# A cross-attention's softmax shifts kept in float16 and turned by a product with an identity

## The chip, the cores and the metric

The kernel runs on one core of one Trainium2 chip. The metric is device time in microseconds (us), from launch to end, as the median over the runs shown. A profiled execution gives the trace. The engines are PE (TensorE, matrix products into PSUM; its weight loads are shown as PEld), DVE (VectorE), ACT (ScalarE), POOL (GpSimd) and SP (the DMA queue).

## What is computed

A decoder of two layers on an input of 4 batches, 512 tokens, width 128, with a context of 4 x 77 tokens. The change touches only the cross-attention of the first layer: 16 heads of width 64, whose keys and values are the 512 tokens themselves and the 77 tokens of the context.

```python
kv_in = jnp.concatenate([x, lat], axis=1)
k = (kv_in @ Wk).reshape(B, F + Q, H, DH).transpose(0, 2, 1, 3)
v = (kv_in @ Wv).reshape(B, F + Q, H, DH).transpose(0, 2, 1, 3)
q = q * scale
sim = jnp.einsum('bhqd,bhfd->bhqf', q, k)
sim = jnp.where(full_mask[:, None, None, :] == 0, -jnp.inf, sim)
sim = sim - jax.lax.stop_gradient(jnp.max(sim, axis=-1, keepdims=True))
alphas = jax.nn.softmax(sim, axis=-1)
out = jnp.einsum('bhqf,bhfv->bhqv', alphas, v)
```

(`x` is the normed context there and `lat` the normed tokens.) After it come a small feed-forward stage, the second layer's self-attention with position slopes, a cross-attention that keeps the largest scores, and a mixture of 32 experts.

## The kernel before

The program is a row of stages. In each stage every engine has its own list of instructions, written out by hand in a fixed order, and engines wait for each other by semaphores. The stage that matters here, the first cross-attention, is named x1 in the code.

Heads are taken in pairs: 4 batches of 8 pairs are 32 pairs. A pair has 5 blocks of keys (4 of 128 tokens, one of the 77 context tokens), so the stage has 160 steps (`STEPS`), and in step n the list of PE is:

- `scores(n)`: for both heads of the pair, scores turned (keys on the partitions, 512 queries along a bank), as four float16 products each: high key by high query, high by low, low by high, and last `pick_shift` by `qs`, which adds minus the row's maximum (the shift) to all scores of that query. It waits until ACT has done the exponentials of step n-1, since the two banks of scores are the same;
- `max_item`: scores of a pair three further on, the other way round (queries on the partitions), from the high halves alone, so that DVE can take their row maxima (line 645 for token keys, line 647 for context keys);
- `make_side`: at most one side product: queries, keys or values of a later pair, a `shift`, a `spread` of inverse denominators;
- `out_project`, in some steps: a float32 product with the output weights (`xwo`);
- `weigh(n-1)`: probabilities times values, float32, two heads beside each other in 64 columns of the array each;
- `denominators`, once per two pairs, from sums that POOL has added up over the key blocks (line 568).

ACT makes the exponentials (line 784) and keeps most side products; POOL adds probabilities; DVE takes maxima, keeps low halves, and for every four pairs inverts the denominators in four parts (`invert`, line 664) spread over four steps, one part after each maximum; ACT then rounds the inverse (line 760), DVE makes its low half `x_rdenl` (line 668), and PE spreads it.

The shifts: DVE's `shift(g)` (lines 657 and 658) reduces the maxima of two pairs (four heads) to one negative maximum per query and head and writes it into `NM`, tile `x_nm`: for each of four token tiles a 128 x 128 block, in which only every 32nd column is used and the rest is zero, from a memset by POOL at the stage's start (line 555). PE's `make_side(("shift", g))` turns the four blocks, so that heads stand on partitions 0, 32, 64, 96 and queries along the bank; `turn` (line 149) issues four float32 transposes against `ident`. ACT copies the bank into `qs`, which is float16 already (line 754), and `scores` of the next two pairs use it. There are 16 shifts: the first in the prologue, before step 0; the others in the second step of each odd pair, ahead of `weigh`, and in pairs 3 and 7 of a batch ahead of an `out_project` that stands between.

`identh` is the float16 identity that the setup makes. The second stage of attention (tiles `a_...`) has a similar shift, kept in float16 and turned by products with `identh` on top of another product.

Of the kernel before, what the change touches and what calls it, by code (L numbers as in the profile page):

```python
# [14 lines left out]
F32, F16, BF16, I32 = mybir.dt.float32, mybir.dt.float16, mybir.dt.bfloat16, mybir.dt.int32  # L15
# [4 lines left out]
P = 128  # L20
B, T, D = 4, 512, 128
NT = T // P
# [38 lines left out]
def build(nc, a, out):  # L61
# [3 lines left out]
    def sb(ctx, name, shape, dt=F32):  # L65
        return ctx.enter_context(nc.sbuf_tensor(name, shape, dt))

    def mm(o, lhsT, rhs, start=True, stop=True):
        return nc.tensor.matmul(o, lhsT, rhs, start=start, stop=stop, skip_group_check=True)  # L69
# [12 lines left out]
    with ExitStack() as top:  # L82
# [31 lines left out]
        identh = sb(top, "identh", [P, P], F16)  # L114
# [31 lines left out]
        def turn(dst_bank, src, n=NT):  # L146

            for t in range(n):
                ins = nc.tensor.transpose(psum[:, dst_bank, t * P:(t + 1) * P], src(t), ident[:])  # L149
            return ins  # L150
# [37 lines left out]
        with nc.Block() as blk:  # L188
            @blk.sync
            def _(sp):  # L190
                for t in range(B):
                    sp.dma_start(xall[:, t * NT:(t + 1) * NT, :], a["x"][t].rearrange("(t p) d -> p t d", p=P)
                                 ).then_inc(x_ins[t], 16)
                    if t == 0:
                        sp.dma_start(cnat[0:C], a["ctx_1024"].rearrange("b c d -> c b d")).then_inc(c_in0, 16)
                        sp.dma_start(col[:], a["columns"]).then_inc(small_in, 16)
                        sp.dma_start(acol[:], a["attn_columns"]).then_inc(small_in, 16)
                sp.dma_start(wT[:], a["square"]).then_inc(sq_in, 16)
                sp.dma_start(mnat[0:C, :], a["mask_turned"]).then_inc(ctx_in, 16)
                for r in (0, 64):  # L200
                    sp.dma_start(mrnat[r:r + 1, :], a["mask_BxS2_ik0"].rearrange("(o b) c -> o (b c)", o=1)
                                 ).then_inc(ctx_in, 16)
                for i, n in enumerate(("L0_xattn_Wq", "L0_xattn_Wk", "L0_xattn_Wv")):
                    sp.dma_start(xw[:, i, :], a[n]).then_inc(xw_in, 16)
                for dst, n in ((awq, "attn_q"), (awk, "attn_k")):
                    sp.dma_start(dst[:], a[n]).then_inc(later_in, 16)
                sp.dma_start(xwo[:], a["L0_xattn_Wo"].rearrange("(p i) d -> i p d", i=P)).then_inc(later_in, 16)
                sp.dma_start(gateT[:], a["gate"]).then_inc(later_in, 16)
                sp.dma_start(ebias[:], a["L1_ffn_e_score_correction_bias"].partition_broadcast(P)).then_inc(later_in, 16)

                for i, n in enumerate(("L1_attn_bo", "L1_xattn_bo")):
                    sp.dma_start(bo_rows[:, i, :], a[n].partition_broadcast(P)).then_inc(later_in, 16)
                sp.wait_ge(later_in, 7 * 16)
# [210 lines left out]
        with ExitStack() as ctx, nc.Block() as blk:  # L424
# [16 lines left out]
            Rh = sb(ctx, "x1_rdenh", [P, T], F16)  # L441
            Rl = sb(ctx, "x1_rdenl", [P, T], F16)
            pm = sb(ctx, "x1_pm", [P, 2, NT, 4, 2])
            NM = sb(ctx, "x1_nm", [P, 2, NT, P])
            qs = sb(ctx, "x1_qs", [P, 2, T], F16)
            own = (slice(0, 64), slice(64, 128))
            rows_of = [P] * NT + [C]
# [11 lines left out]
            def side_item(n):  # L459

                b, s = divmod(n, PER_BATCH)
                pair = n // XCH
                c = n % XCH
                if c in (0, 2) and pair + 4 < PAIRS:
                    return ("q" if c == 0 else "k", pair + 4)
                if c == 1 and pair % 2 == 1 and pair + 1 < PAIRS:
                    return ("shift", (pair + 1) // 2)
                if s in (1, 3, 4, 8, 19):
                    return ("v", 2 * b + 1, (1, 3, 4, 8, 19).index(s))
                if s in (21, 23, 24, 28, 38) and b + 1 < B:  # L470
                    return ("v", 2 * b + 2, (21, 23, 24, 28, 38).index(s))
                if s in (9, 11, 13, 14) and b >= 1:
                    return ("spread", 8 * b - 4 + (9, 11, 13, 14).index(s))
                if s in (29, 31, 33, 34):
                    return ("spread", 8 * b + (29, 31, 33, 34).index(s))
                if s == 18 and b + 1 < B:
                    return ("turn", b + 1)
                return None
# [6 lines left out]
            for n in range(STEPS):  # L485
                x = side_item(n)
# [15 lines left out]
            def bank_of(x):  # L502
                return order[items[x]][1]

            def occupant(x):

                for y, bank in order[items[x] - 1::-1] if items[x] else []:
                    if bank == bank_of(x):
                        return y
                return None  # L510
# [43 lines left out]
            def _(pool):  # L554
                nc.gpsimd.memset(NM[:], 0.0).then_inc(nm_zero, 1)
                for pair in range(PAIRS):
# [14 lines left out]
            def _(dve):  # L571
# [80 lines left out]
                def shift(g):  # L652
                    dve.wait_ge(max_taken, 2 * XCH * (g + 1))
                    if g >= 2:
                        dve.wait_ge(side_made, items[("shift", g - 2)] + 1)
                    nm = NM[:, g % 2].rearrange("p t (j c) -> p t j c", c=32)[:, :, :, 0]
                    link(nc.vector.tensor_reduce(nm, pm[:, g % 2], AX.X, ALU.max, negate=True))
# [147 lines left out]
            def _(pe):  # L805
# [5 lines left out]
                def make_side(x):  # L811
                    y = occupant(x)
                    if y is not None and y[0] == "turn":
                        pe.wait_ge(kvf_kept, y[1] + 1)
                    elif y is not None:
                        pe.wait_ge(side_kept_a if kept_by_act(y) else side_kept_v, kept(y))
                    kind, n, o = x[0], x[1], psum[:, bank_of(x), :]
                    if kind in ("q", "k"):
                        b, cols = n // XP, slice(n % XP * P, (n % XP + 1) * P)
                        pe.wait_ge(kvl_kept, b + 1)  # L820
                        w = 0 if kind == "q" else 1
                        ins = split_mm(o, xwh[:, w, cols], xwl[:, w, cols], kvh[:, b % 2, :], kvl[:, b % 2, :])
                    elif kind == "kc":
                        cols = slice(n * P, (n + 1) * P)
                        ins = split_mm(o[:, 0:B * CPAD], xwh[:, 1, cols], xwl[:, 1, cols],
                                       cth[:].rearrange("p b c -> p (b c)"), ctl[:].rearrange("p b c -> p (b c)"))
                    elif kind == "v":
                        b, e, c = n // 2, n % 2, x[2]
                        pe.wait_ge(kvl_kept, b + 1)
                        cols = slice(e * 512, (e + 1) * 512)  # L830
                        if c < NT:
                            src = slice(c * P, (c + 1) * P)
                            ins = split_mm(o, kvh[:, b % 2, src], kvl[:, b % 2, src], xwh[:, 2, cols], xwl[:, 2, cols])
                        else:
                            ins = split_mm(o[0:C], cth[:, b, 0:C], ctl[:, b, 0:C], xwh[:, 2, cols], xwl[:, 2, cols])
                    elif kind == "turn":
                        pe.wait_ge(normed_a, n + 1)
                        ins = turn(bank_of(x), lambda t: hall[:, n % 2 * NT + t, :])
                    elif kind == "shift":
                        pe.wait_ge(nm_ready, n + 1)  # L840
                        ins = turn(bank_of(x), lambda t: NM[:, n % 2, t, :])
                    elif kind == "spread":
                        g = n // 4
                        pe.wait_ge(rl_kept, g + 1)
                        sel = den_spread[:, n % 4 // 2, n % 2, :]
                        mm(o, sel, Rh[:], stop=False)
                        ins = mm(o, sel, Rl[:], start=False)
                    ins.then_inc(side_made, 1)
# [98 lines left out]
                for n in range(STEPS):  # L947
# [6 lines left out]
                    x = side_item(n)  # L954
# [227 lines left out]
        with ExitStack() as ctx, nc.Block() as blk:  # L1182
# [10 lines left out]
            pr = sb(ctx, "a1_p", [P, NT, 4, T])  # L1193
            NM = sb(ctx, "a1_nm", [P, 2, NT, P], F16)
            osb = sb(ctx, "a1_o", [P, 2, T])
# [35 lines left out]
            for n in range(-1, STEPS):  # L1231
                x = ("shift", 0) if n < 0 else side_item(n)
# [54 lines left out]
            def _(dve):  # L1287
                link = Chain(dve, a_chain1)
                TT = B * NT
                nc.vector.memset(NM[:], 0.0)  # L1290
                for t in range(TT):
# [64 lines left out]
                def take_max(i):  # L1356
# [4 lines left out]
                    dve.wait_ge(a_mx, i + 1)  # L1361
                    nm = NM[:, g % 2, qt].rearrange("p (j c) -> p j c", c=32)
                    w = (qt + 1) * P
# [981 lines left out]
```

## Time and profile before

| what | value |
|---|---|
| median of 3 runs | 1232.06 us (1231.89 to 1235.08) |
| the profiled execution's own time | 1231.23 us |
| its span, first to last instruction | 1229.5 us |
| granted TensorE clock, mean | 0.949 of full speed |
| PE busy | 1056.6 us (86%) |
| DVE, ACT, POOL busy | 774.5, 622.7, 531.8 us |

How to read it: the profiled execution took 1231.23 us, of which the span is 1229.5 us and 1.7 us lie around it. It stands 0.8 us below the median of the runs. Busy time is a mean over stages with different limits. "Granted clock" is the share of full speed (2.4 GHz; the lower level is 1.2 GHz) that PE had. Matmuls are pipelined: one that lasts 0.38 us may be followed by the next after 0.21 us, so a row's start to the next row's start is what counts.

### The profile page before, as it was taken

How to read it: one execution, taken by the hardware profiler on the slowest of the kernel's cores; microseconds unless marked ns; L12 is line 12 of the kernel's file. 1: busy time of each engine (PE TensorE's matmuls, PEld its weight loads, DVE VectorE, ACT ScalarE, POOL GpSimd, SP SyncE). 2: the span in 40 equal slices, each digit the busy share in tenths (PEclk: the TensorE clock that was granted, in tenths of full speed). 3: DMA queues.
4: the chain of work that ended last, by engine and by line, in shares of the span. 5: the costliest groups of instructions: out<-in, count | busy, mean ns of one | idle time of the engine just before them, and what ended most of it. 6: DMA issues, size and time to landing. Idle time of an engine off the chain costs nothing. (4 is left out here: it accounts for less than half of the span.)

```text
span 1229.5 us, 17481 instructions
## 1 busy us (share of the span) xinstructions
PE 1056.6 (86%) x6149; PEld 427.5 (35%) x6162; DVE 774.5 (63%) x1572; ACT 622.7 (51%) x1083; POOL 531.8 (43%) x374
## 2 busy tenths in 40 slices
PE   3679999999999999999465889898868887689997
PEld 2223323332323232332132334343335544344443
DVE  6875574656565656540675667766449885856665
ACT  5345555555555545444242566655627654444453
POOL 5216655556556656575400212122228542145554
PEclk9799999999999999999697999999969999899998
DMA  4000000000000000000200000000000000000000
GB/s 154 1 1 1 1 1 1 1 1 1 1 1 2 1 1 1 1 1 1 110 0 9 9 10 14 10 10 9 6 0 1 2 1 2 0 1 10 10 4 14
DMA packets 10849, 12.35 MB, mean 10 GB/s; under 512 B 2005, under 2 KB 9739, under 8 KB 10507
## 3 DMA queue, kind: packets, MB, share of 16 engines
q1 hardware_dynamic: 10763, 11.22, 2.9%
q8 instruction: 51, 0.84, 0.3%
q14 instruction: 35, 0.29, 0.1%
HBM read 8.07 MB, written 1.05 MB: 7 GB/s over the span
## 5 line engine op out<-in xcount | busy, mean ns | idle before, releaser
L568 POOL TENSOR_TENSOR x_acc<-x_acc,x_p 128x1024 f32<-128x1024 f32 (+1 forms) x96 | 226.0, 2354 | 86.6 <-ACT x_p L784 85.5
L645 DVE TENSOR_REDUCE x_pm<-psum 128x2 f32<-128x1024 f32 x128 | 156.6, 1226 | 130.6 <-PE psum L69 130.5
L784 ACT ACTIVATE x_p<-psum 128x512 f32<-128x512 f32 x256 | 139.0, 595 | 160.7 <-PE psum L69 160.7
L69 PE MATMUL psum<-x_p,x_v 128*64 128x512 f32 (+1 forms) x640 | 173.8, 620 | 0.0
L1370 DVE TENSOR_REDUCE a_nm<-psum 128x2 f16<-128x768 f32 (+1 forms) x96 | 101.1, 1053 | 66.9 <-PE psum L69 66.5
L1283 POOL TENSOR_SCALAR_AFFINE_SELECT a_p<-a_p 128x512 f32<-128x512 f32 x64 | 40.6, 635 | 233.5 <-ACT a_p L1466 233.5
L568 POOL TENSOR_TENSOR x_acc<-x_p 128x1024 f32<-128x1024 f32 x32 | 75.2, 2350 | 150.2 <-ACT x_p L784 150.2
L2046 POOL TENSOR_TENSOR moe_hl<-moe_hm,moe_hh 128x512 f16<-128x512 f32 x68 | 79.0, 1162 | 118.2 <-ACT moe_hh L2172 118.2
L1466 ACT ACTIVATE a_p<-psum 128x1024 f32<-128x1024 f32 (+1 forms) x96 | 84.6, 881 | 86.7 <-PE psum L69 85.7
L1731 POOL TENSOR_TENSOR x_e<-x_e,x_ge 128x462 f32<-128x462 f32 (+1 forms) x48 | 50.4, 1055 | 55.6 <-ACT x_e L1861 55.5
L2178 ACT ACTIVATE moe_sg<-psum 128x512 f32<-128x512 f32 x68 | 40.6, 597 | 65.8 <-PE psum L69 65.4
L2082 DVE TENSOR_TENSOR moe_th<-psum,moe_sg 128x512 f32<-128x512 f32 x64 | 44.2, 691 | 46.4 <-PE psum L69 33.3
L784 ACT ACTIVATE x_p<-psum,mcol 77x512 f32<-77x512 f32 x64 | 40.3, 678 | 61.2 <-PE psum L69 61.2
L69 PE MATMUL psum<-a_kbd,a_qg 128*128 128x512 f16 (+1 forms) x176 | 52.0, 371 | 20.6 <-DVE a_nm L1370 17.3
L69 PE MATMUL psum<-a_qg,a_kbd 128*128 128x512 f16 (+3 forms) x256 | 52.2, 306 | 14.0 <-ACT a_p L1466 11.8
L69 PE MATMUL psum<-x_qs,pick_shift 64*128 64x512 f16 (+1 forms) x320 | 63.4, 378 | 0.0
L69 PEld LDWEIGHTS psum<-x_p,x_v 128*64 128x64 f32 (+1 forms) x640 | 31.9, 135 | 72.5 <-issue 71.3
L647 DVE TENSOR_REDUCE x_pm<-psum 128x8 f32<-128x624 f32 x32 | 25.8, 805 | 48.7 <-PE psum L69 48.7
L69 PE MATMUL psum<-x_qh,x_kh 64*128 64x512 f16 x256 | 52.9, 390 | 0.8 <-ACT x_qs L754 0.8
L69 PE MATMUL psum<-moe_xh,gu_hi 128*128 128x512 f16 x136 | 52.3, 385 | 0.7 <-DVE moe_hm L2089 0.7
L69 PE MATMUL psum<-x_kh,x_qh 64*128 64x512 f16 x256 | 50.2, 379 | 2.9 <-DVE x_pm L645 2.7
L69 PE MATMUL psum<-moe_xl,gu_hi 128*128 128x512 f16 x136 | 52.2, 384 | 0.0
(386 smaller groups left out, 2196.0 us busy)
## 6 DMA issues: line engine op xcount, KB each, us to landing
ffn_gu<-in_gate_up SPq DMA_DIRECT2D x1, 2176.0 KB, 8.4
a_kbd<-a_kg SPq DMA_DIRECT2D x64, 32.0 KB, 1.8
ffn_dn<-in_down SPq DMA_DIRECT2D x1, 1088.0 KB, 10.6
xall<-in_x SPq DMA_DIRECT2D x4, 256.0 KB, 3.5
out<-xall SPq DMA_DIRECT2D x4, 256.0 KB, 2.3
wT<-in_square SPq DMA_DIRECT2D x1, 704.0 KB, 6.4
xw<-in_L_xattn_Wq SPq DMA_DIRECT2D x1, 512.0 KB, 6.3
xw<-in_L_xattn_Wk SPq DMA_DIRECT2D x1, 512.0 KB, 7.2
```

The lines of the kernel that those rows point to most:

```text
L69: return nc.tensor.matmul(o, lhsT, rhs, start=start, stop=stop, skip_group_check=True)
L568: nc.gpsimd.tensor_tensor(dst, first, pr[0:k, c, :, :], ALU.add).then_inc(sum_done, 1)
L645: ins = nc.vector.tensor_reduce(pm[:, g, c, k::2, 0], psum[:, w:w + 2, :], AX.X, ALU.max)
L647: ins = nc.vector.tensor_reduce(pm[:, g, :, k::2, 1].rearrange("p t e -> p e t"), psum[:, w:w + 2, 0:NT * CPAD].rearrange("p e (t c) -> p ...
L784: nc.scalar.activation(pr[0:k, c, e, :], psum[0:k, S0 + e, :], ACT.Exp, bias=mcol[0:C, b:b + 1] if c == NT else 0.0).then_inc(exp_done, 1)
L1283: nc.gpsimd.affine_select(out=p, in_=p, compare_op=ALU.is_ge, fill=0.0, base=0, pattern=[[0, 4], [1, P]], channel_multiplier=-1).then_inc( ...
L1370: nc.vector.tensor_reduce(nm, src, AX.X, ALU.max, negate=True).then_inc(a_mt, 1)
L1466: nc.scalar.activation(dst, src, ACT.Exp).then_inc(a_e, 1)
L1731: nc.gpsimd.tensor_tensor(e, e, ge[:, k % RING, 0:nh, :], ALU.mult).then_inc(c_p, 1)
L2046: nc.gpsimd.tensor_tensor(hl[:, k % 3, :], hm[:, k % 3, :], hh[:, k % 3, :], ALU.subtract).then_inc(m_hl, 1)
L2082: nc.vector.tensor_tensor(th[:, k % 2, :], psum[:, S0 + k % 2, :], sg[:, k % 3, :], ALU.mult).then_inc(m_th, 1)
L2178: nc.scalar.activation(sg[:, k % 3, :], psum[:, G0 + k % 2, :], ACT.Silu, scale=1.0 / W_UP).then_inc(m_sg, 1)
```

## The change

The tile `NM` is declared in float16, and the four transposes of a shift become four products: the block of `NM` is the stationary operand, the float16 identity the moving one.

```diff
-            NM = sb(ctx, "x1_nm", [P, 2, NT, P])
+            NM = sb(ctx, "x1_nm", [P, 2, NT, P], F16)
...
                     elif kind == "shift":
                         pe.wait_ge(nm_ready, n + 1)
-                        ins = turn(bank_of(x), lambda t: NM[:, n % 2, t, :])
+                        for t in range(NT):
+                            ins = mm(o[:, t * P:(t + 1) * P], NM[:, n % 2, t, :], identh[:])
```

Nothing else is edited. The number of instructions, their order and their waits stay: 64 transposes become 64 products, DVE's two instructions per shift write float16 in place of float32, and POOL's memset fills half the bytes.

## Rows read from the trace of the kernel before

**Rows 1.** The page, part 2: granted TensorE clock in 40 slices, tenths.

```profile
PEclk9799999999999999999697999999969999899998
```

**Rows 2.** Busy time of the engines in two stretches of stage x1.

```profile
core 0: us, PE busy (x) PEld busy (x) DVE busy (x) ACT busy (x) POOL busy (x), PEclk, DMA share, GB/s
200.00:260.00 60.00, 58.94 (x372) 18.29 (x371) 34.46 (x39) 31.62 (x60) 35.14 (x15) 1.00 0.01 1
...
560.00:612.00 52.00, 33.92 (x152) 11.08 (x148) 19.36 (x63) 15.54 (x32) 27.97 (x16) 0.81 0.17 65
```

**Rows 3.** Waits from 74 to 600 us: who waited for whom; total, times, longest.

```profile
DVE x_pm L645 <- PE psum L69: 130.5, 117, 3.9
...
PE psum L69 <- DVE x_rdenl L668: 13.8, 8, 5.0
```

**Rows 4.** Instructions on tile x_nm: ns min/median/max, first and last start.

```profile
L149 PE MATMUL psum<-ident,x_nm x64: 272/273/329, 75.6 to 541.7; 128*128 128x128 f32 x64
...
L658 DVE TENSOR_SCALAR x_nm<-x_nm x16: 181/184/186, 75.3 to 538.3; 128x16 f32<-128x16 f32 x16
L555 POOL MEMSET x_nm<- x1: 951/951/951, 45.4 to 45.4; 128x1024 f32 x1
```

**Rows 5.** Timeline of PE around shift 2, ahead of weigh: start, us.

```profile
128.66 0.38 PE L69 MATMUL psum<-x_kh,x_qh 64*128 64x512 f16 x2
128.97 0.66 PE L149 MATMUL psum<-ident,x_nm 128*128 128x128 f32 x4
129.56 0.65 PE L69 MATMUL psum<-x_p,x_v 128*64 128x512 f32 x2
```

**Rows 6.** Timeline of PE in the second stage: fours of float16 products, their followers.

```profile
745.35 0.40 PE L69 MATMUL psum<-a_qg,a_kbd 128*128 128x128 f16 x4
745.59 0.38 PE L69 MATMUL psum<-mask_kq,identb 128*128 128x512 bf16 x1
...
882.04 0.39 PE L69 MATMUL psum<-identh,a_nm 128*128 128x128 f16 x4
...
883.11 0.40 PE L69 MATMUL psum<-a_qg,a_kbd 128*128 128x128 f16 x4 [0.68 <-ACT a_p L1466]
883.43 0.53 PE L69 MATMUL psum<-a_p,a_v 128*32 128x384 f32 x4
```

**Rows 7.** Instructions on tile a_nm, the second stage's float16 shift.

```profile
L69 PE MATMUL psum<-identh,a_nm x64: 219/219/314, 672.8 to 882.2; 128*128 128x128 f16 x64
L1374 DVE TENSOR_SCALAR a_nm<-a_nm x16: 202/204/205, 671.6 to 880.4; 128x16 f16<-128x16 f16 x16
```

**Rows 8.** Timeline of PE in x1: a float16 side product in the shift's place.

```profile
156.03 0.38 PE L69 MATMUL psum<-x_kh,x_qh 64*128 64x512 f16 x2
156.34 0.39 PE L69 MATMUL psum<-x_kvh,xwh 128*128 128x512 f16 x1
```

**Rows 9.** Timeline of PE around shift 4, ahead of an output product.

```profile
192.58 0.66 PE L149 MATMUL psum<-ident,x_nm 128*128 128x128 f32 x4
193.08 1.02 PE L69 MATMUL psum<-x_oT,xwo 128*128 128x512 f32 x2
```

**Rows 10.** Timeline around the first shift, in the prologue.

```profile
75.59 0.63 PE L149 MATMUL psum<-ident,x_nm 128*128 128x128 f32 x4 [2.60 <-DVE x_nm L658]
76.26 0.59 ACT L754 CAST x_qs<-psum 128x512 f16<-128x512 f32 x1 [3.05 <-PE psum L149]
...
76.99 0.61 PE L69 MATMUL psum<-x_qh,x_kh 64*128 64x512 f16 x2 [0.77 <-ACT x_qs L754]
```

**Rows 11.** Timeline after shift 3: what DVE, POOL and PE wait for.

```profile
162.18 1.23 DVE L645 TENSOR_REDUCE x_pm<-psum 128x2 f32<-128x1024 f32 x1 [0.69 <-PE psum L69]
...
163.18 2.35 POOL L568 TENSOR_TENSOR x_acc<-x_acc,x_p 128x1024 f32<-128x1024 f32 x1 [0.43 <-ACT x_p L784]
...
165.13 1.23 DVE L645 TENSOR_REDUCE x_pm<-psum 128x2 f32<-128x1024 f32 x1 [0.32 <-PE psum L69]
...
169.17 0.38 PE L69 MATMUL psum<-x_rdenh,den_spread 128*128 128x512 f16 x1 [1.06 <-DVE x_rdenl L668]
```

## The prediction

> **What bounds the kernel now.** I read the page first. The granted clock [rows 1] lies at or near full speed in the slices of stage x1 (about the third to the eighteenth, 31 us each) and falls where stages change. Then the windows. From 200 to 260 us PE is busy 58.94 of 60 us at clock 1.00, while DVE, ACT and POOL are busy little more than half of it [rows 2]; so in x1 PE sets the pace. The waits say the same from the other side: DVE waits 130.5 us for PE before its maxima, while PE waits for a single chain of weight in the whole stage, the inverse denominators (x_rdenl), 8 times for 13.8 us [rows 3]. A microsecond taken from PE's list in x1 is therefore worth a microsecond of the end, unless one of those few waits eats it. That is the question to settle, beside the price of the edited instructions.
>
> **What the change removes and adds on PE.** There are 64 transposes, four for each of 16 shifts, first at 75.6 and last at 541.7 us [rows 4]. What one four occupies is read from start to start, as the instructions are pipelined. Ahead of `weigh`, the four start at 128.97 and the next product at 129.56: 0.59 us [rows 5]. Four float16 products of the very shape that replaces them (128 x 128 stationary, 128 columns moving), followed by a float32 product into a strip of columns as `weigh` is too, start at 883.11, and the follower at 883.43: 0.32 us [rows 6]. The new shift in the second stage has the same pace: four take 0.39 us in all, one alone 0.219, so three steps of 0.057 [rows 6, 7], against three of (0.66 - 0.27) / 3 = 0.13 for the transposes [rows 4, 5]. The difference is 0.27 us from rows rounded to 0.01; I take 0.26.
>
> The way in does not change. Float16 scores of 64 rows precede the shift, and the transposes start 0.31 us after them (128.66 to 128.97) [rows 5]; a float16 side product of 128 rows, in the same place in another step, also starts 0.31 us after them (156.03 to 156.34) [rows 8]. So nothing of that is won by the type of the shift, and nothing lost.
>
> By the written-out order, the shifts in pairs 3 and 7 of a batch stand ahead of an output product: of the 15 shifts behind the prologue these are 6 (pair 7 of three batches, pair 3 of three), and 9 stand ahead of `weigh`. For the six, the transposes occupy 193.08 - 192.58 = 0.50 us [rows 9]. No row shows a float32 product with 128 columns of weights behind a 128-column float16 product, so this exit is bounded. If it follows as a product of 16-bit operands does, the four occupy 745.59 - 745.35 = 0.24 us [rows 6] and 0.26 is saved. If the follower cannot come sooner behind the last product than behind the last transpose, which is 193.08 - 192.58 - (0.66 - 0.27) = 0.11 us, the four take 0.40 - 0.22 = 0.18 for three steps [rows 6, 7] plus 0.11, in all 0.29, and 0.21 is saved. I take 0.21, since the follower is the same float32 product, with float32 weights.
>
> The first shift lies open on the path: PE has waited 2.60 us for it, and ACT and then PE's scores wait for its result [rows 10]. Here first start to last end counts: 0.63 us for the transposes [rows 10], 0.40 for four float16 products that also begin after a wait [rows 6]: 0.23 saved.
>
> **What it does to DVE and POOL.** DVE's clamp of a shift takes 184 ns in float32 [rows 4]; the second stage's clamp of the same shape in float16 takes 204 [rows 7], 20 ns more. For the reduce, no float16 row of the shape is in the trace; I give it the same 20 ns, with bounds of nothing and 0.2 us (its neighbour's whole duration). In 15 shifts that hides in DVE's waits for PE [rows 3] and would have to fill idle time of 0.3 us or more [rows 11] to matter; in the first it is on the path: 0.04 us lost. POOL's memset of NM, 0.95 us at 45.4 [rows 4], ends nearly 30 us before the first use; halving its bytes is worth nothing. ACT's copy into `qs` is the same instruction on the same PSUM bank.
>
> **Does the saving reach the end?** A four that ends 0.26 us sooner must not run into the chain of the denominators, the one that PE waits for. Seven odd shifts (3 to 15) precede such a wait, about 10 us later. After shift 3, DVE's next maximum has waited 0.69 us for PE, the one after it 0.32, and POOL's next sum 0.43 for ACT, which follows PE [rows 11]. These are larger than 0.26 and each engine starts when PE lets it, so chain and PE's arrival move together, and the 1.06 us wait at 169.17 [rows 11] stays as long and comes sooner. I carry all 16.
>
> The sum: 9 x 0.26 + 6 x 0.21 + 0.23 - 0.04 = 2.34 + 1.26 + 0.19 = 3.79 us; with the other exit 9 x 0.26 + 6 x 0.26 + 0.19 = 4.09. Against the profiled execution's own 1231.23 us that is 1227.4; that execution ran 0.83 us below the median of the runs, so of the median, 1232.06 - 3.8 = 1228.3 us. Two of the three runs agree within 0.2 us and one lies 3 above; about 0.3%, 3.7 us, is what a measurement of this kernel can tell from no change. My sum lies on that border.
>
> **The rivals.** *No gain:* a product of a moving identity costs as much as a transpose, in this place. Then only DVE's 0.04 us changes: 1232.1. For it speaks that no row shows such products between 64-row scores and `weigh`; against it, both neighbours of the place are priced in [rows 5, 6, 8]. The Trainium skill (Perfetto Trace Analysis, Transposes) says that a logical transposition should use the transpose and not a plain product, since transposes have paths that skip the arithmetic; by that rule it would be 1232.1 or more. The trace disagrees for this pair of types: 0.13 us from transpose to transpose in float32, 0.057 from product to product in float16 [rows 4, 5, 6, 7]. Chance 0.06.
>
> *Eaten by the chain:* if after a shift the reciprocals are bound by something other than PE, the 7 shifts ahead of the denominator waits save nothing. Then 3.79 - 7 x 0.26 = 1.97: 1230.1. It decides when DVE's or POOL's idle time behind the shift is under 0.26; the rows show 0.32 to 0.69 [rows 11], but for one instance. Chance 0.12.
>
> *Slower, by the clock:* the mean clock is 0.949, so with two levels (1.2 and 2.4 GHz) PE is at the lower one for 0.051 / 0.5 = 10% of the span, 125 us; such stretches lie where PE waits, as from 560 to 612 us, at 0.81 [rows 2]. The shift of the prologue stands between two waits, 2.60 and 0.77 us [rows 10], and all later waits move by up to 3.8 us. If the falls come otherwise, each microsecond at the lower level costs half of one: cancelling 3.8 takes 7.6 us more at that level, and being slower by 3.7 takes 15, an eighth more than now: 1235.8. Nothing in the rows asks for so much. Chance 0.06.
>
> *More than the sum:* the other exit together with the clock's chance on the good side, some 4 us less at the lower level, so 2 us: 1232.06 - 4.1 - 2 = 1226.0. Chance 0.10.
>
> **How the numbers follow.** The forecast, all 16 carried, has 0.66, and its own range is 1227.4 to 1229.0 (sum of 3.8 to 4.1, half a microsecond for the medians, and a little less where the first shift's 0.19 is lost). The range of 8 in 10 reaches to the eaten chain and towards the clock's good side: 1226.7 to 1230.9. Of the forecast's 0.66 the border at 3.7 us cuts off 0.24, so faster has 0.42 + 0.10 = 0.52; same has 0.24 + 0.12 + 0.06 + 0.01 = 0.43; slower 0.05.
>
> **What would show it.** In the changed kernel's trace: 64 products on x_nm of about 0.22 us, fours of 0.39 instead of 0.66; from their start to `weigh` 0.32 to 0.33, to the output product 0.24 to 0.29; the six inner waits for x_rdenl still 1.06 us; the stretch from the second shift to the last shorter by 8 x 0.26 + 6 x 0.21 = 3.3 us; DVE's clamp near 204 ns. It is wrong if those waits grow by what the fours save, if the fours keep a pace of 0.13, or if the clock in the later slices differs by a hundredth or more.

## The result and the profile after

| | before | after |
|---|---|---|
| median, 5 runs each | 1232.31 us | 1225.77 us (1224.56 to 1227.63) |
| profiled execution; its span | 1231.23; 1229.5 us | 1225.12; 1223.4 us |
| mean granted clock | 0.949 | 0.947 |

The ratio is 0.9943 (95% interval 0.9927 to 0.9959): 7 us faster, between 5.1 and 9.0, where 3.8 had been forecast and 1226.7 was the low end of the range. The direction was right; about 3 us more came than the sum holds.

First the terms of the sum. The changed kernel's instructions on tile x_nm (ns min/median/max, first and last start):

```profile
L69 PE MATMUL psum<-identh,x_nm x64: 216/219/230, 75.7 to 538.1; 128*128 128x128 f16 x64
L657 DVE TENSOR_REDUCE x_nm<-x_pm x16: 224/224/228, 75.1 to 534.6; 128x16 f16<-128x32 f32 x16
L658 DVE TENSOR_SCALAR x_nm<-x_nm x16: 201/202/205, 75.4 to 534.9; 128x16 f16<-128x16 f16 x16
L555 POOL MEMSET x_nm<- x1: 952/952/952, 45.3 to 45.3; 128x1024 f16 x1
```

Then PE's timeline around the same two shifts as before, 2 ahead of `weigh` and 4 ahead of an output product:

```profile
128.28 0.38 PE L69 MATMUL psum<-x_kh,x_qh 64*128 64x512 f16 x2
128.60 0.40 PE L69 MATMUL psum<-identh,x_nm 128*128 128x128 f16 x4
128.92 1.08 PE L69 MATMUL psum<-x_p,x_v 128*64 128x512 f32 x4
...
191.69 0.40 PE L69 MATMUL psum<-identh,x_nm 128*128 128x128 f16 x4
191.93 1.08 PE L69 MATMUL psum<-x_oT,xwo 128*128 128x512 f32 x2
192.93 0.65 PE L69 MATMUL psum<-x_p,x_v 128*64 128x512 f32 x2
```

The way in is 0.32 us as it was 0.31 [rows 5], and the four with their exit take 0.32 us instead of 0.59, as [rows 6] had it. Ahead of the output product the exit is the short one, 0.24 us instead of 0.50 [rows 9]; but the two output products then take 1.00 us to the next start, where they took 0.95 before (from 193.08 to the next start at 194.03), so at the step's end 0.21 is saved, as forecast.

The first shift and the row after shift 3 that answers to [rows 10, 11]:

```profile
75.73 0.38 PE L69 MATMUL psum<-identh,x_nm 128*128 128x128 f16 x4 [2.65 <-DVE x_nm L658]
76.15 0.59 ACT L754 CAST x_qs<-psum 128x512 f16<-128x512 f32 x1 [2.86 <-PE psum L69]
...
161.29 1.23 DVE L645 TENSOR_REDUCE x_pm<-psum 128x2 f32<-128x1024 f32 x1 [0.43 <-PE psum L69]
162.29 2.35 POOL L568 TENSOR_TENSOR x_acc<-x_acc,x_p 128x1024 f32<-128x1024 f32 x1 [0.17 <-ACT x_p L784]
...
168.28 0.38 PE L69 MATMUL psum<-x_rdenh,den_spread 128*128 128x512 f16 x1 [1.06 <-DVE x_rdenl L668]
```

DVE's and POOL's idle time shrank by 0.26 us each, and the wait of 1.06 us stayed, as argued. Up to the scores behind the last shift, then, the sum came true: the two traces move apart in 15 steps of 0.26 or 0.20 us, 3.7 with the first shift.

The surplus is at one place, the last of the seven inner waits for the denominators, in pair 29. Three engines there, before:

```profile
547.71 5.09 POOL L568 TENSOR_TENSOR x_acc<-x_acc,x_p 128x1024 f32<-128x1024 f32 x2
547.75 2.85 DVE L668 SCALAR_TENSOR_TENSOR x_rdenl<-hT,x_rdenh 128x512 f16<-128x512 f32 x1 [6.02 <-ACT x_rdenh L760]
...
550.74 0.53 PE L69 MATMUL psum<-x_rdenh,den_spread 128*128 128x512 f16 x1 [2.43 <-DVE x_rdenl L668]
```

and after:

```profile
544.07 0.69 DVE L668 SCALAR_TENSOR_TENSOR x_rdenl<-hT,x_rdenh 128x512 f16<-128x512 f32 x1 [5.73 <-ACT x_rdenh L760]
544.12 2.85 POOL L568 TENSOR_TENSOR x_acc<-x_acc,x_p 128x1024 f32<-128x1024 f32 x1
...
544.91 0.38 PE L69 MATMUL psum<-x_rdenh,den_spread 128*128 128x512 f16 x1 [0.28 <-DVE x_rdenl L668]
```

Before, POOL's sum starts 0.04 us ahead of DVE's low inverse, and DVE's instruction takes 2.85 us. After, DVE starts 0.05 us ahead, takes 0.69, and now POOL's sum is the long one, 2.85 instead of some 2.35. PE's wait falls from 2.43 to 0.28 us. What follows on PE, first before, then after:

```profile
551.62 1.98 PE L69 MATMUL psum<-x_p,x_v 128*64 128x512 f32 x4
553.53 0.61 PE L69 MATMUL psum<-x_qh,x_kh 64*128 64x512 f16 x2
...
555.85 0.39 PE L69 MATMUL psum<-x_qh,x_kh 64*128 64x512 f16 x1
```

```profile
545.43 1.08 PE L69 MATMUL psum<-x_p,x_v 128*64 128x512 f32 x4
546.44 0.39 PE L69 MATMUL psum<-x_qh,x_kh 64*128 64x512 f16 x2
...
548.42 0.39 PE L69 MATMUL psum<-x_qh,x_kh 64*128 64x512 f16 x1
```

From 550.74 to 555.85 are 5.11 us, from 544.91 to 548.42 are 3.51: 1.6 us more for the same work. The granted clock in these two stretches is 0.67 and 1.00, which makes some 3.4 us at the lower level before and none after. So in the two traces, up to there, 3.7 us of fours, 2.15 of wait and 1.6 of clock; of these 7.4 us the profiled execution gives 1.3 back in later stages (the spans differ by 6.1).

The Trainium skill (SBUF — State Buffer, "SBUF: two separate sides") says that DVE and POOL share a pair of ports as an exclusive lock, that among the users are DVE instructions with two SBUF inputs against a POOL one that reads SBUF, and that whichever starts first keeps it for its whole instruction while the other waits. The trace agrees: x_rdenl has two inputs in SBUF and lasts 2.85 or 0.69 us by who came first; where it comes second, it ends 0.55 us after POOL's sum. It could have been read before: the six other inner x_rdenl take 2.43 us each behind a POOL sum that started 0.47 us earlier (166.13 and 166.60 in the first), while the last in the stage, with POOL idle, takes 0.69.

### The profile page after: what moved, and what is told of

Its sections match the earlier page's. It is cut to its first block and busy times, and to the rows that moved or that the text cites. A ratio compares the mean times of both kernels' runs of the same rounds, so it can differ in the third digit from the quotient of the medians.

```text
span 1223.4 us, 17494 instructions
## 1 busy us (share of the span) xinstructions
PE 1053.5 (86%) x6162; PEld 425.2 (35%) x6162; DVE 773.2 (63%) x1572; ACT 622.6 (51%) x1083; POOL 533.0 (44%) x374
```

## The experiments

Theory A: the surplus comes from the order of POOL's third sum and DVE's x_rdenl in pair 29. Theory B: it is the clock's chance in stages that all moved by 3.8 us. All times are medians, with ratios to runs of the kernel before on the same chip: 1231.89 us in the first four, 1233.09 in the other four. The traces are of one execution of each kernel; whether the order in pair 29 was the same in all its other runs isn't shown.

**The last shift alone.** DVE writes the last shift into a second tile, in float16, which POOL zeroes with one more memset at the stage's start.

```diff
+            NH = sb(ctx, "x1_nh", [P, 2, NT, P], F16)
...
-                        ins = turn(bank_of(x), lambda t: NM[:, n % 2, t, :])
+                        if n == 15:
+                            for t in range(NT):
+                                ins = mm(o[:, t * P:(t + 1) * P], NH[:, n % 2, t, :], identh[:])
+                        else:
+                            ins = turn(bank_of(x), lambda t: NM[:, n % 2, t, :])
```

> Edit: the kernel before, with a second, float16 tile for the last of the 16 shifts alone, turned by products; the other 15 stay float32 transposes. Theory A (the surplus comes from who goes first at the last wait for the inverse denominators: one four shortened by 0.26 us behind pair 29 lets DVE's x_rdenl start before POOL's sum): x_rdenl takes about 0.69 instead of 2.85 us, PE's wait there falls from 2.43 to about 0.3, and with the clock fall that the wait brings gone the stage ends 3.4 to 3.9 us sooner, of which later stages may give back up to 1.3: 1228.4 to 1229.9. Theory B (the surplus is chance of the clock in stages that all moved): only the four's own 0.26 us, about 1232.0, x_rdenl still 2.85.

Measured: 1229.87 us, ratio 0.9982 (0.9971 to 0.9994), 2.2 us (0.7 to 3.6) faster with one shift of sixteen. The same place in its trace:

```profile
549.25 0.69 DVE L670 SCALAR_TENSOR_TENSOR x_rdenl<-hT,x_rdenh 128x512 f16<-128x512 f32 x1 [5.73 <-ACT x_rdenh L762]
549.29 2.86 POOL L570 TENSOR_TENSOR x_acc<-x_acc,x_p 128x1024 f32<-128x1024 f32 x1
...
550.09 0.38 PE L69 MATMUL psum<-x_rdenh,den_spread 128*128 128x512 f16 x1 [0.28 <-DVE x_rdenl L670]
```

DVE goes first, by 0.04 us. A shortening of 0.26 us bought 2.2 at the end; theory B has no place for that.

**All but the last.** The same edit with `n < 15`.

> Edit: the kernel before, with 15 shifts in float16 and turned by products; the last, in pair 29, stays a float32 transposition. Theory A: the 15 fours save 9 x 0.26 less one, 6 x 0.20 and 0.19, about 3.5 us, the last wait stays 2.43 us and x_rdenl 2.85: 1228.8, as the prediction's sum has it. Theory B: the surplus comes with the shift of 3.5 us as well, about 1226.

Measured: 1229.56 us, ratio 0.9985 (0.9970 to 0.9999), 1.9 us faster, with an interval from 0.1 to 3.7 that just takes in the forecast of 3.5. The order is the old one:

```profile
544.86 5.10 POOL L570 TENSOR_TENSOR x_acc<-x_acc,x_p 128x1024 f32<-128x1024 f32 x2
544.89 2.85 DVE L670 SCALAR_TENSOR_TENSOR x_rdenl<-hT,x_rdenh 128x512 f16<-128x512 f32 x1 [6.02 <-ACT x_rdenh L762]
...
547.89 0.38 PE L69 MATMUL psum<-x_rdenh,den_spread 128*128 128x512 f16 x1 [2.44 <-DVE x_rdenl L670]
```

Fifteen shorter shifts do not bring the surplus; the trace holds their own sum only.

**The order alone, in the kernel before.**

```diff
                             first = dst
+                        if c == 3 and pair == 29:
+                            pool.wait_ge(rl_kept, pair // 4)
                         nc.gpsimd.tensor_tensor(dst, first, pr[0:k, c, :, :], ALU.add).then_inc(sum_done, 1)
```

> Edit: the kernel before with float32 transposes everywhere; POOL's third sum of pair 29 waits until DVE has made x_rdenl. Theory A: without any change of the shifts the last wait falls from 2.43 to about 0.3 us and 1.0 to 1.5 us of slow clock behind it go too; 1228.6 to 1230. Theory B: at most the wait itself, and the time within 0.1% of before if the wait was off the path.

Measured: 1229.38 us, ratio 0.9976 (0.9965 to 0.9988), 3.0 us faster with no shift touched:

```profile
547.58 0.69 DVE L670 SCALAR_TENSOR_TENSOR x_rdenl<-hT,x_rdenh 128x512 f16<-128x512 f32 x1 [6.02 <-ACT x_rdenh L762]
...
548.42 0.38 PE L69 MATMUL psum<-x_rdenh,den_spread 128*128 128x512 f16 x1 [0.28 <-DVE x_rdenl L670]
548.44 2.35 POOL L570 TENSOR_TENSOR x_acc<-x_acc,x_p 128x1024 f32<-128x1024 f32 x1 [1.04 <-DVE x_rdenl L670]
```

**The old order put back, a first attempt.**

```diff
+            pad = sb(ctx, "x1_pad", [P, P])
...
                     dve.wait_ge(rh_kept, g + 1)
+                    if g == 6:
+                        nc.vector.memset(pad[:], 0.0)
                     nc.vector.scalar_tensor_tensor(Rl[:], R[:], DEN_UP, Rh[:], ALU.mult, ALU.subtract
...
```

> Edit: the changed kernel with one small DVE memset (128 x 128, of a tile that nothing reads, 0.1 to 0.2 us) ahead of the seventh x_rdenl, so that POOL's sum starts first. Theory A: x_rdenl takes 2.4 to 2.85 us again, PE's wait is 2.3 to 2.6 us, and of the change's gain only the sum of the fours stays: 1228.2 to 1229. Theory B: 0.2 us later than the changed kernel, about 1226.

Measured: 1224.65 us, ratio 0.9942 (0.9930 to 0.9954), like the changed kernel; theory A's number missed. The trace says why the attempt fell short of its aim:

```profile
544.62 2.93 POOL L569 TENSOR_TENSOR x_acc<-x_acc,x_p 128x1024 f32<-128x1024 f32 x1
544.63 0.17 DVE L670 MEMSET x_pad<- 128x128 f32 x1 [5.79 <-ACT x_rdenh L763]
544.72 0.63 DVE L671 SCALAR_TENSOR_TENSOR x_rdenl<-hT,x_rdenh 128x512 f16<-128x512 f32 x1
```

x_rdenl was moved to 0.10 us behind POOL's start and still went first, POOL's sum being the long one. Either the memset, 0.01 us behind POOL, had already won the place for DVE, or something else let DVE through; no run parts these. So who starts first by the trace is not the whole rule: with a lead of the same 0.10 us, POOL loses here and wins in the next run.

**The old order put back by way of ACT.**

```diff
+            pad = sb(ctx, "x1_pad", [P, 64])
...
                         act.wait_ge(rl_kept, g)
+                    if g == 6:
+                        nc.scalar.copy(pad[:], R[:, 0:64])
                     nc.scalar.mul(Rh[:], R[:], DEN_UP).then_inc(rh_kept, 1)
```

> Edit: the changed kernel with one small ACT copy (128 x 64, into a tile that nothing reads, about 0.2 us) ahead of the seventh rounding of the inverse, so that DVE's x_rdenl comes about 0.2 us later and POOL's third sum of pair 29 starts first. Theory A (who starts first has the other wait for its whole instruction): x_rdenl takes 2.4 to 2.7 us, PE's last wait 2.4 to 2.6, the clock falls behind it, and the time is 1228.3 to 1229.3: what the sum of the fours alone gives. Theory B (the first of the two is not what matters): 0.2 us over the changed kernel.

Measured: 1228.77 us, ratio 0.9964 (0.9952 to 0.9976), 4.4 us faster than before instead of 7:

```profile
544.37 5.09 POOL L569 TENSOR_TENSOR x_acc<-x_acc,x_p 128x1024 f32<-128x1024 f32 x2
...
544.48 2.78 DVE L669 SCALAR_TENSOR_TENSOR x_rdenl<-hT,x_rdenh 128x512 f16<-128x512 f32 x1 [5.87 <-ACT x_rdenh L763]
...
547.40 0.38 PE L69 MATMUL psum<-x_rdenh,den_spread 128*128 128x512 f16 x1 [2.51 <-DVE x_rdenl L669]
```

A copy of 0.25 us that nothing reads costs about 2.6 us (the difference of the two ratios; their intervals just touch), and what remains fits the sum of the fours, forecast at 3.8. With the order alone at 3.0, the parts make 7.4 of the measured 7.0. The other pair, the last shift alone and all but the last, makes only 4.1 by the medians (0.9 to 7.3 if their intervals are added); inside the stage that pair adds up too, as the table below shows. (In the trace of the last shift alone the stage's first scores start at 78.66 us, 1.7 us later than before, which the table's stretch leaves out.)

**The clock behind the wait.**

```diff
                         g = n // 4
+                        if n == 24:
+                            for _ in range(10):
+                                mm(o, xwh[:, 0, 0:P], kvh[:, 1, :])
                         pe.wait_ge(rl_kept, g + 1)
```

> Edit: the kernel before with ten products of 128 x 512 in float16 ahead of the last wait for x_rdenl, into the bank that the awaited product then overwrites, so that PE works through 2.2 us of that wait. It prices the clock fall behind the wait alone. If the fall costs 1.2 to 1.5 us (the offset that the changed kernel gains from 550.7 to 556), the wait's end stays where it is and the stage runs 1.2 to 1.5 us sooner from there: 1230.6 to 1231. If the fall has nothing to do with the wait, the time stays within 0.3 us of before.

Measured: 1232.68 us, ratio 0.9997 (0.9986 to 1.0008): inconclusive. Inside the stage the effect is there: the awaited product starts at 550.27, no sooner by the stage's own start than before, and the next step's scores at 551.82, 1.55 us on, where before they came 2.79 us on (550.74 to 553.53); the second step of pair 30 comes 1.7 us sooner. By the end of the span nothing of it is left (1229.6 against 1229.5 us), and the median is 0.4 us lower, anywhere from 1.7 lower to 1.0 higher. The trace shows where the lead went: the next stage's first product on ffn_h starts 3.0 us sooner (609.9 for 612.9), the second attention's first on a_nm 0.9 sooner and its last 0.6 later, and the granted clock is 0.78 and 0.71 from 592 to 640 and from 640 to 672 us, where it was 0.82 and 0.76. So the clock's part is real in the stage and not shown at the end.

**Product and type apart.**

```diff
-                        ins = turn(bank_of(x), lambda t: NM[:, n % 2, t, :])
+                        for t in range(NT):
+                            ins = mm(o[:, t * P:(t + 1) * P], NM[:, n % 2, t, :], ident[:])
```

> Edit: the kernel before, NM left in float32, the transposes replaced by float32 products with the float32 identity (order of operands as in the change). It parts the operation from the type. If the float16 operands are what pays, the pace of the four stays at 0.11 us or slower, and the time is that of before or up to 2 us more (a float32 product of 512 columns is followed after 0.43 us, so 128 columns by 0.107). If the plain product is what pays, the four take 0.32 us and the time falls as in the changed kernel.

Measured: 1239.60 us, ratio 1.0057 (1.0037 to 1.0077), 7.0 us slower, more than either price expected. PE's timeline at shift 1:

```profile
101.36 1.16 PE L69 MATMUL psum<-ident,x_nm 128*128 128x128 f32 x8
102.45 1.08 PE L69 MATMUL psum<-x_p,x_v 128*64 128x512 f32 x4
```

Each plain float32 product is two instructions, and the shift takes 1.09 us instead of 0.59: 0.50 more, which 16 times is 8.0 where 7.0 (4.6 to 9.5) was measured. In pair 29 the order is that of before and the wait is 2.44 us, but the granted clock in the 5.08 us behind it (558.52 to 563.60) is 1.00: a long wait there doesn't always bring the clock down. So for float32 the Trainium skill's rule (Perfetto Trace Analysis, Transposes) holds, the transposition is the cheaper; for float16 the product beats the float32 transposition by 0.27. With the product, it is the type that pays. A float16 transposition wasn't run; what it would take stays open.

**DVE first at all seven places.** The changed kernel with POOL's wait as above, for `pair % 4 == 1 and pair >= 5`.

> Edit: the changed kernel; POOL's third sum of the seven pairs in which x_rdenl is made waits for x_rdenl. Theory A: the six inner x_rdenl fall from 2.43 to 0.69 us, PE's six waits of 1.06 us go, and nothing waits for POOL's later sums: 6 x 1.06 = 6.3 us less than the changed kernel, 1219.0 to 1220.0. Theory B (PE would then wait for something else in the chain, ACT's exponentials or POOL's sums): half of it or less, 1222.5 or more.

Measured: 1219.24 us, ratio 0.9888 (0.9870 to 0.9907): 13.8 us faster than before, and as expected more than 6 us under the changed kernel (6.5 by the medians). PE's waits for x_rdenl in the stage, 8 of 13.8 us before [rows 3], are down to 2:

```profile
PE psum L69 <- DVE x_rdenl L670: 5.3, 2, 5.0
```

Behind shift 3, DVE goes first and PE no longer waits:

```profile
166.32 0.69 DVE L670 SCALAR_TENSOR_TENSOR x_rdenl<-hT,x_rdenh 128x512 f16<-128x512 f32 x1 [0.24 <-ACT x_rdenh L762]
...
167.18 2.35 POOL L570 TENSOR_TENSOR x_acc<-x_acc,x_p 128x1024 f32<-128x1024 f32 x1 [1.93 <-DVE x_rdenl L670]
...
167.77 0.39 PE L69 MATMUL psum<-x_rdenh,den_spread 128*128 128x512 f16 x1
```

The side by side of one stretch, from the first scores of step 0 to those of the second step of pair 30, in the profiled executions:

| kernel | stretch, us | against before | POOL ahead of x_rdenl in pair 29, us | last inner wait, us |
|---|---|---|---|---|
| before | 478.86 | | 0.04 | 2.43 |
| after | 471.54 | -7.32 | -0.05 | 0.28 |
| last shift alone | 474.94 | -3.92 | -0.04 | 0.28 |
| all but the last | 475.42 | -3.44 | 0.04 | 2.44 |
| order alone | 475.09 | -3.77 | -0.86 | 0.28 |
| after, DVE's memset | 471.84 | -7.02 | 0.10 | 0.36 |
| after, ACT late | 475.17 | -3.69 | 0.10 | 2.51 |
| after, DVE first at all seven | 465.08 | -13.78 | -0.86 | 0.28 |

But for the run with DVE's memset, the wait is long where POOL leads and short where DVE leads, whatever the shifts are. Both pairs of parts add up to the -7.32 of the changed kernel: -3.69 and -3.77 within 0.14 us, -3.92 and -3.44 within 0.04.

## Why the prediction was right and wrong, point by point

- PE bound the stage, and the price of a four: right. 0.27 us saved ahead of `weigh`, as taken from the second stage's rows; 0.2 in the six steps with an output product, the taken end, though by another way: the exit was the short one of 0.24 us and the output products gave 0.05 back.
- DVE and POOL: the clamp is 202 ns as forecast from its neighbour; the reduce 224 against 188, 36 ns more where 20 were taken, within its bounds. The memset filled half the bytes in the same 0.95 us, which was worth nothing either way. The first shift: 0.19 us, as summed.
- The six inner waits: right, they kept 1.06 us and came sooner.
- The step that failed: "chain and PE's arrival move together" for all seven. It was read from shift 3 and carried to shift 15. In pair 29 POOL had less room. Its sums there, before (two rows) and after (two rows):

```profile
542.55 2.35 POOL L568 TENSOR_TENSOR x_acc<-x_p 128x1024 f32<-128x1024 f32 x1 [1.90 <-ACT x_p L784]
545.21 7.59 POOL L568 TENSOR_TENSOR x_acc<-x_acc,x_p 128x1024 f32<-128x1024 f32 x3 [0.32 <-ACT x_p L784]
...
539.12 2.35 POOL L568 TENSOR_TENSOR x_acc<-x_p 128x1024 f32<-128x1024 f32 x1 [1.87 <-ACT x_p L784]
541.62 7.85 POOL L568 TENSOR_TENSOR x_acc<-x_acc,x_p 128x1024 f32<-128x1024 f32 x3
```

Before, the sum ahead of the decisive one (the first of the three) starts 0.32 us behind the end of the one before it and waits for ACT; after, 0.15 behind, with no wait. 0.15 is also the spacing of POOL's next sum before (547.71, one of 2.35 behind 545.21), so of the 0.26 us that the four saved POOL could follow only 0.17. So POOL came 3.59 us sooner and DVE's x_rdenl, on a chain that PE sets, 3.68 (547.75 to 544.07), and a lead of 0.04 us turned into one of -0.05. Rival "eaten by the chain" looked at the right engines. Its condition, idle time under 0.26, wasn't met by the 0.32 as shown, only once POOL's own spacing of 0.15 is taken off; and it took the matter for a loss. What the room decides there is who goes first, and that is worth 2.15 us of wait and, in the traces, 1.6 of clock.
- The clock, as a rival for more: the prediction gave it 2 us on the good side by chance, and its 1226.0 lies 0.2 us from the measured 1225.77. That is luck: the other exit, its first term, brought 0.21 by the step's end and not 0.26, and the clock's 1.6 us came together with the shorter wait, which that rival did not name. Whether the clock's part lasts to the end stays open.

## What to carry to other kernels

Where two engines can hold each other up for a whole instruction, a sum of shortened instructions is not enough: look in the trace for pairs of them that overlap, and price both orders; where they start within a tenth of a microsecond of each other, a small change elsewhere can turn the order. An instruction whose duration differs between its instances (0.69 and 2.4 to 2.85 us here) marks such a pair, and a wait that puts the short one first can be worth more than the change one came for: here 6.5 us for one added wait in POOL's list. A float32 transposition on PE of data that are rounded to float16 right behind it can be a float16 product; the same product in float32 costs more than the transposition.

## What the runs showed of the hardware that was not expected

- For a DVE instruction with two SBUF operands beside a POOL sum, a lead of 0.04 us either way went with 0.69 or 2.85 us. Where it came second, it ended 0.55 us after the sum; where it came first, the sum took 2.85 us instead of 2.35. In one run, with a memset ahead of it on DVE, it went first though POOL's sum started 0.10 us earlier by the trace.
- POOL's memset of 128 x 1024 takes 0.95 us in float32 and in float16.
- A plain float32 product of 128 columns went out as two instructions, 0.126 us from start to start ((1.16 - 0.275) / 7, of eight with 0.275 us each), so 0.25 per product, against 0.13 for the transposition and 0.057 for float16.
